# A four-layer sequence kernel: third block's units as one pipeline of eight, and the ends of both expert mixtures moved beside their batches

## The chip, the cores and the metric

One core of a Trainium2 chip. The metric is the device time of one execution in microseconds (us), lower is better; each kernel is given by the median of its runs. Engines are named as in the profile: PE (TensorE, matmul), PEld (its weight load), DVE (VectorE), ACT (ScalarE), POOL (GpSimd), SP (SyncE, which here only issues DMAs).

## The reference

The input is 8 batches of 512 tokens with 128 channels (f32). Eight layers follow each other on the residual stream:

```python
x = x + L0_attn(layernorm(x)); x = x + L0_ffn(layernorm(x))
x = x + L1_attn(layernorm(x)); x = x + L1_ffn(layernorm(x))
x = x + L2_attn(layernorm(x)); x = x + L2_ffn(layernorm(x))
x = x + L3_attn(layernorm(x)); x = x + L3_ffn(layernorm(x))
```

The layers that matter here:

```python
def L1_ffn(x):                       # "units" and mixture 1
    y = ln(x + mha(x)) * g1 + be1    # 4 heads of 32, sequences of 64, 8 experts, top 1
    idx = argmax(y @ Wg.T)
    return ln(y + (relu(y @ W1[idx] + b1[idx]) @ W2[idx] + b2[idx])) * g2 + be2

def L2_attn(x):                      # state space layer: 256 inner channels, 16 states
    h = exp(delta * A) * h + (delta * xs) * Bp ;  y = sum(h * Cp)   # a scan over 512 tokens
    return (y + xs * D) * silu(z) @ W_out

def L2_ffn(x):                       # mixture 2: top 2 of 8 experts
    out = sum of the two weighted expert outputs
    return ln(out) + x

def L3_attn(x):                      # 16 heads of 8, full 512x512 scores
    return softmax(q k^T * scale) v Wo
```

## The kernel before

The residual stream lives in SBUF as tiles of 128 tokens by 128 channels, four tiles (NT) to a batch. The program is a sequence of stages, each with an all-engine barrier at its end: attention 0, mixture 0, attention 1, the units (L1_ffn up to the routing), mixture 1's expert blocks, the state space layer, routing 2, mixture 2's expert blocks, attention 3, and the last layer.

Inside a stage the order of each engine's work is written out by hand. A lane is a generator that yields a due time ahead of each step; `take_turns` (L155) merges the lanes of an engine, smallest due time first, into one program:

```python
due = [[next(p), n, p] for n, p in enumerate(programs)]
while due:
    first = min(due, key=lambda d: (d[0], d[1]))
    mark = next(first[2], None)
```

The engines then run their programs in that order, each step waiting on semaphores; the due times say nothing else. Newer stages run lanes directly (`run_lanes`, L231). The units still run in the older form: `round_of` (L932) with `plan_b` makes two streams, each with four units one after the other, the second offset by `OFFSET_B` = 22 of a written stage length of 40. A unit is 64 positions of all 8 sequences, 512 tokens. `mha` (L1269) normalises it on DVE with the inverse deviation from POOL (`norm_vector`, `norm_gpsimd`), turns it on PE, projects q, k, v, writes the scores of four heads to four banks, subtracts the maxima and sums on whole 128x2048 tiles (L1304, L1305, L1309), exponentiates on ACT (L1347), turns the weights (L1387), copies them (L1350), multiplies by the values (L1393), projects (L1402), normalises again and adds g1 and be1 on DVE (L1326, L1327). `router` (L1179) turns the result, works out the logits (L1197), the mask and each token's slot (L1205 to L1237), and POOL scatters the rows to memory with four indirect DMAs (L1244). A unit's router runs beside the start of the next unit of its stream. Each stream has one of two groups of four PSUM banks.

`blocks_all` (L1408) then runs the experts over the sorted rows and writes them back. A block loads w_c (L927, the state space weights) and a block `prepare` works out two tables from them (L2265, L2270).

`mamba_all` (L1636) first finishes mixture 1: `vector_ends` (L1700) and `gpsimd_ends` (L1723) read back each batch, add (L1706), take statistics (L1708, L1711), wait for POOL's rstd (L1727 to L1734), scale (L1716), multiply by g2 and add (L1719, L1721). All eight batches' ends are due at 1, 8, 15 ... Then batch by batch come a norm (L1743), projections, a polynomial for the softplus (L1756 to L1777, DVE), and the scan: for each of 16 states one product of 1024 elements (L1682) and two scans (L1697) on DVE, with the decay on ACT (L1848), the weighing by C on POOL (L1803) and the sum on PE (L1925).

Attention 3 (`attention_all`) first finishes mixture 2: for each batch ACT weighs the first expert's rows (L527), DVE adds the weighted second (L495), takes statistics (L499, L502) and scales (L507) after POOL's rstd (L519), and adds (L510). All eight are due every 7 written us around the first batches' own start; the tables Qs and Ks of four slots are cleared by DVE (L542, L543):

```python
def mixed_at(b):
    return begin(0) - 14.0 + 7.0 * b
```

The batch's own norm (L452), turn, projections (L850), the split into bf16 parts on ACT and POOL (L582, L586) and its placement by DMAs (L713) follow; then the core goes over all scores: maxima from a first product (L740, L421), then scores again (L763), exponentials (L611), values (L791).

Of the kernel before, what the change touches and what calls it, by code (L numbers as in the profile page):

```python
# [21 lines left out]
P = 128  # L22
# [149 lines left out]
def build(nc, x, pa, pb, pc, pd, pk, pkb, w1e, w2e, unused, out):  # L172
    top = ExitStack()
    with top:
# [16 lines left out]
        scattered, emptied = Tally(top.enter_context(nc.semaphore("scattered"))), Tally(top.enter_context(nc.semaphore("emptied")))  # L191
        back = [Tally(top.enter_context(nc.semaphore(f"back_{i}"))) for i in range(4)]
# [145 lines left out]
        def attention_all(tag, xres, w, scale, slot, causal=False, corners=False, swapped=None, double=None, bo=None,  # L338
# [4 lines left out]
            with ExitStack() as ctx:  # L343
# [140 lines left out]
                def mixed_at(b):  # L484
                    return begin(0) - 14.0 + 7.0 * b

                def vector_mixed(dve):

                    link = links["vector"]
                    for b in range(B):  # L490
                        g, other = mixed_in[:, 0, b % 4], mixed_in[:, 1, b % 4]
                        yield mixed_at(b) + 1.5
# [7 lines left out]
                        link(dve, i)  # L500
                        for j in range(NT):
                            i = dve.bn_aggr(mom2[:, b % 2, j, :], stats2[:, b % 2, j, :])  # L502
                        i.then_inc(S("mixed_moments"), 1)
                        yield mixed_at(b) + 6.0
# [7 lines left out]
                def gpsimd_mixed(gp):  # L512
                    for b in range(B):
                        yield mixed_at(b) + 4.5
# [3 lines left out]
                        links["gpsimd"](gp, gp.tensor_scalar(small2[:, b % 2, 0], mom2[:, b % 2, :, 1], EPS, None, ALU.add))  # L518
                        gp.tensor_tensor(small2[:, b % 2, 1], small2[:, b % 2, 0], mhalf[:, :],  # L519
                                         ALU.pow).then_inc(S("mixed_rstd"), 1)  # L520

                def scalar_mixed(act):
                    for b in range(B):
                        yield mixed_at(b)
                        act.wait_ge(S("mixed_loaded_%d" % b), 32)
                        for j in range(NT):
                            i = act.activation(mixed_in[:, 0, b % 4, j, :], mixed_in[:, 0, b % 4, j, :], ACT.Identity,  # L527
# [392 lines left out]
        def load_weights(pairs):  # L920
            def body(block):
                @block.sync
                def _(sp):
# [5 lines left out]
                    sp.wait_ge(load_sem, loads[0])  # L929
            stage_block(body)  # L930
# [248 lines left out]
        def router(wb, hold, run, counted, slots):  # L1179
# [3 lines left out]
            def route(st, room, n):  # L1183
                bank, link, m = banks[:, st.index], st.chain["vector"], n // 2
                h2T = room([P, T])
                best, eq, first, pos = room([P, NT]), room([P, NT, E8]), room([P, NT]), room([P, NT, E8])
# [63 lines left out]
            def last(st, n):  # L1250
# [11 lines left out]
                def gpsimd(gp):  # L1262
                    yield from parts["gpsimd"](gp, 8.0)
# [1190 lines left out]
```

## Time and profile before

| | us |
|---|---|
| median of 3 runs | 3426.71 (3421.91 to 3429.63) |
| the profiled execution | 3426.09 |
| its span | 3424.3 |
| units (1274.3 to 1585.7) | 311.4 |
| load of w_c and `prepare` (1698.1 to 1706.3) | 8.2 |
| state space stage up to the first scan (1706.3 to 1787.1) | 80.8 |
| scan (1787.1 to 2456.9) | 669.8 |
| attention 3 up to the first scores (2776.6 to 2893.7) | 117.1 |
| core of attention 3 (2893.7 to 3290) | 396.3 |

The profiled execution is one of the program on the chip; its span is 1.8 us shorter than its time. Busy shares over the whole span are PE 73%, DVE 67%, ACT 43%, POOL 31%, with a mean granted TensorE clock of 0.827; as the stages have different limits, each is read by itself, in the table of windows. A row of that table gives the stretch and its length, then for each engine its busy time and in brackets the number of its instructions, then the granted clock as a share of full speed, the busy share of the DMA engines and GB/s. A row of the timeline gives start, duration, engine, line, operation, output and inputs, how many instructions stand in the row, and in brackets the engine's idle time ahead of it and what ended it.

### The profile page before, as it was taken

Reading aid. Unit: us, or ns where it says so; the run is one execution under the profiler, and the core shown is the slowest. Engines: PE = TensorE matmul, PEld = TensorE weight load, DVE = VectorE, ACT = ScalarE, POOL = GpSimd, SP = SyncE. Lnnn points to the kernel's source line nnn. Section 1 sums busy time; section 2 is a strip of 40 time slices with the busy share of each in tenths; the row PEclk is TensorE's granted clock in tenths of the full one; section 3 lists DMA queues with packets and bytes.
Section 4 is the critical chain, followed back from the end, with each engine's and each line's share of the span. In section 5 each row is a group of like instructions: output and inputs, shape, how many; then the busy total and the mean of one; then the engine's idle time right before and its main releaser. Section 6 shows DMA issues by size and latency. Waiting matters only on the chain. (4 is left out here: it accounts for less than half of the span.)

```text
span 3424.3 us, 48844 instructions
## 1 busy us (share of the span) xinstructions
PE 2483.7 (73%) x17446; PEld 1249.4 (36%) x17454; DVE 2288.6 (67%) x4575; ACT 1471.0 (43%) x2775; POOL 1075.4 (31%) x1118
## 2 busy tenths in 40 slices
PE   3999987884888865665627777777524934999986
PEld 1333334452444434544612222222214931333334
DVE  4888868774677645453278888888642247888854
ACT  1777761110555541111324444444311212777751
POOL 3223104332221101222335555555573422111001
PEclk9999997775899976666867877778857965999998
DMA  5111100001111201004720000000015932111100
GB/s 162 31 38 30 28 1 0 1 0 22 39 36 33 45 21 26 14 16 133 248 69 0 1 0 0 0 0 0 2 36 178 308 125 45 33 25 39 20 4 22
DMA packets 129299, 157.00 MB, mean 46 GB/s; under 512 B 18016, under 2 KB 110432, under 8 KB 128448
## 3 DMA queue, kind: packets, MB, share of 16 engines
q1 hardware_dynamic: 119392, 139.91, 15.3%
q0 software_dynamic: 6592, 13.56, 1.1%
q8 instruction: 139, 2.28, 0.3%
q14 instruction: 104, 0.85, 0.1%
q10 hardware_dynamic: 3072, 0.40, 0.1%
HBM read 95.56 MB, written 25.59 MB: 35 GB/s over the span
## 5 line engine op out<-in xcount | busy, mean ns | idle before, releaser
L421 DVE TENSOR_REDUCE a_mx<-banks 128x1 f32<-128x512 f32 (+3 forms) x1536 | 882.3, 618 | 251.6 <-PE banks L740 121.6
L611 ACT ACTIVATE a_prob<-banks 128x512 f32<-128x512 f32 (+3 forms) x1536 | 773.2, 545 | 364.7 <-PE banks L773 147.0
L763 PE MATMUL banks<-a_Qs,a_Ks 64*128 64x512 bf16 (+3 forms) x1536 | 508.2, 365 | 48.0 <-ACT a_prob L611 40.7
L740 PE MATMUL banks<-a_Ks,a_Qs 63*128 63x512 bf16 (+3 forms) x1536 | 498.4, 372 | 31.5 <-DVE a_mx L421 17.7
L791 PE MATMUL banks<-a_prob,a_vaug 128*32 128x256 f32 (+2 forms) x5632 | 444.3, 388 | 0.7 <-ACT a_prob L611 0.5
L1803 POOL TENSOR_TENSOR m_hc<-m_h,m_cs 128x512 f32<-128x512 f32 x256 | 330.6, 1307 | 280.2 <-DVE m_h L1697 280.1
L1925 PE MATMUL banks<-m_hc,kc 128*128 128x512 f32 x512 | 336.8, 756 | 108.6 <-POOL m_hc L1803 89.0
L1697 DVE TENSOR_TENSOR_SCAN m_h<-banks,m_u 128x512 f32<-128x512 f32 x256 | 301.5, 1209 | 0.0
L1848 ACT ACTIVATE banks<-m_dt,acoef 128x512 f32<-128x512 f32 x256 | 175.8, 690 | 282.0 <-DVE m_h L1697 281.7
L740 PEld LDWEIGHTS banks<-a_Ks,a_Qs 63*128 63x128 bf16 x1536 | 126.2, 94 | 386.1 <-DVE a_mx L421 196.9
L1682 DVE TENSOR_TENSOR m_u<-m_dtx,banks 128x1024 f32<-128x1024 f32 x128 | 155.4, 1214 | 95.2 <-PE banks L1906 92.6
L763 PEld LDWEIGHTS banks<-a_Qs,a_Ks 64*128 64x128 bf16 x1536 | 139.2, 93 | 188.1 <-ACT a_prob L611 151.5
L1925 PEld LDWEIGHTS banks<-m_hc,kc 128*128 128x128 f32 x512 | 101.5, 225 | 275.4 <-POOL m_hc L1803 201.7
L791 PEld LDWEIGHTS banks<-a_prob,a_vaug 128*32 128x32 f32 x5632 | 111.9, 109 | 138.3 <-issue 111.7
L329 PE MATMUL banks<-kc,a_h 128*128 128x128 f32 x96 | 18.5, 323 | 168.3 <-POOL a_h L572 168.3
L557 POOL TENSOR_SCALAR a_small<-a_mom 128x4 f32<-128x4 f32 x24 | 5.5, 231 | 412.0 <-DVE a_mom L455 412.0
L1024 POOL TENSOR_TENSOR a_room<-a_room 128x512 f32<-128x512 f32 x72 | 96.8, 1359 | 109.0 <-ACT a_room L1036 108.5
L582 POOL TENSOR_TENSOR a_r<-a_q,a_parts 128x1024 f32<-128x1024 f32 x24 | 51.1, 2131 | 217.2 <-ACT a_parts L661 186.7
L1500 POOL DMA_INDIRECT rows_back<-c_ob,c_yb x71 | 68.2, 960 | 110.2 <-DVE c_ob L1565 109.9
L749 PE MATMUL banks<-kb 64*128 64x64 bf16 x512 | 97.6, 200 | 0.0
L1541 ACT ACTIVATE c_hb<-banks 128x512 f32<-128x512 f32 x71 | 42.4, 597 | 125.0 <-PE banks L1519 76.8
L1053 PE MATMUL banks<-a_hT,w_a 128*128 128x512 f32 x144 | 93.9, 766 | 2.2 <-ACT a_room L1036 2.2
(402 smaller groups left out, 4617.7 us busy)
## 6 DMA issues: line engine op xcount, KB each, us to landing
c_wbuf<-in_w2e SPq DMA_DIRECT2D x71, 512.0 KB
b_wbuf<-in_w1e SPq DMA_DIRECT2D x39, 578.0 KB
a_Ks<-a_parts SPq DMA_DIRECT2D x288, 64.0 KB
a_Qs<-a_parts SPq DMA_DIRECT2D x288, 64.0 KB
rows_in<-in_unused SPq DMA_DIRECT2D x1, 4579.5 KB, 16.8
c_yb<-rows_in SPq DMA_DIRECT2D x71, 64.5 KB
a_mixed_in<-rows_back SPq DMA_DIRECT2D x16, 256.0 KB, 3.2
a_Qs<-a_negm ACTq DMA_DIRECT2D x192, 2.0 KB
```

Of the source, the lines that this page charges most:

```text
L421: dve.tensor_reduce(mx[:, g % 2, col:col + 1], M[:, k % 3, 0:keys[j]], AX.X, ALU.max).then_inc(S("max_read"), 1)
L611: act.activation(prob[:, n % 8, first_query[kt]:T], Sc[:, n % 2, first_query[kt]:T], ACT.Exp, scale=scale).then_inc(S("exped"), 1)
L740: i = pe.matmul(M[:, k % 3, 0:keys[j]], Qs[lo:lo + LAST, b % 4, pair, j * P:(j + 1) * P], Ks[lo:lo + LAST, b % 4, pair, 0:keys[j]], start= ...
L749: pe.matmul(M[:, k % 3, q:q + HALF], tri_table("maxL0", lo), tri_table("maxR0", lo), start=False, stop=False)
L763: i = pe.matmul(Sc[:, n % 2, q0:T], Ks[lo:lo + HALF, b % 4, pair, kt * P:(kt + 1) * P], Qs[lo:lo + HALF, b % 4, pair, q0:T], start=True, s ...
L791: i = pe.matmul(V[32 * hl:32 * hl + 32, g % 2, q0:q1], vaug[:, b % 3, kt, g % NG * GH + hl, :], prob[:, (4 * a + hl) % 8, q0:q1], start=kt ...
L1024: gp.tensor_tensor(hid[:, c, :], relu[:, c % 2, :], relu[:, c % 2, :], ALU.mult).then_inc(S("squared"), 1)
L1682: dve.tensor_tensor(u[:, k % 3], dtx[:, b % 2], Bs.unsqueeze(1).broadcast_to([P, NCH, T]), ALU.mult).then_inc(S("u_ready"), 1)
L1697: dve.tensor_tensor_scan(h[:, n % 4, :], A[:, c, :], u[:, (k - 1) % 3, c, :], 0.0, ALU.mult, ALU.add).then_inc(S("scanned"), 1)
L1803: gp.tensor_tensor(hc[:, n % 6, :], h[:, n % 4, :], cs[:, k % 4, :], ALU.mult).then_inc(S("weighed"), 1)
L1848: act.activation(A[:, c, :], dt[:, b % 2, c, :], ACT.Exp, scale=acoef[:, c * DS + k % DS:c * DS + k % DS + 1]).then_inc(S("decayed"), 1)
L1925: pe.matmul(Y[:, c, :], ident, hc[:, (NCH * k + c) % 6, :], start=n == 0, stop=n == DS - 1, skip_group_check=True).then_inc(S("summed"), 1)
```

## The change

Four parts. (1) `units_all` takes the place of `router`, `mha` and `plan_b`: all eight units are lanes of one pipeline with a written step of 17; the softmax goes head by head (maximum on DVE, exponential with the maximum as bias on ACT, turn on PE, copy on ACT, values on PE), the sum comes from a column of ones beside v, the eleven other matmul results of a unit share two PSUM banks in the order of `MARKS`, and bo, g1 and be1 are applied on POOL. (2) w_c is loaded by the block that loads w_b, behind it in the queue, and mixture 1's SP waits for it; `prepare` becomes the first step of `mamba_all`. (3) The ends of mixture 1 for batches 4 to 7 are due 14 and 9 ahead of their own batch, with g2 and the last addition on POOL; those of 0 to 3 stay at the start with the second half of one behind the first half of the next. (4) The ends of mixture 2 for batches 2 to 7 are due 24 ahead of their own batch, with weighing, scaling and addition on POOL; the first two slots of Qs and Ks are cleared ahead of the first ends.

The diff, cut to its core (`MARKS` and the lanes of `units_all` with their due times; the waits on buffers of the unit two before are left out):

```diff
-        def load_weights(pairs):
+        def load_weights(pairs, ahead=()):
...
                     sp.wait_ge(load_sem, loads[0])
+                    for tensor, src in ahead:
+                        ahead_loaded.add(sp.dma_start(tensor[:, :], src))
...
+                UNIT = 17.0
+                MARKS = {"y": 6.0, "q": 8.5, "k": 10.0, "v": 11.5, "av0": 22.5, "av1": 26.5, "o": 30.0, "out": 32.5,
+                         "hold": 43.0, "logits": 45.5, "counts": 48.5}
+                def M_of(name, n):
+                    return M[:, uses[name, n] % 2, :]
...
+                def vector_pre(dve, n):
+                    t, r = begin(n), n % 2
                     yield t
+                    dve.wait_ge(S("x_loaded_%d" % n), 16 * SB)
...
+                    yield t + 4.0
+                    dve.wait_ge(S("rstd"), n + 1)
...
+                    yield t + 12.8
+                    wait_written(dve, "v", n)
...
+                def vector_core(dve, n):
+                    for head in range(SH):
+                        yield t + 16.5 + 1.2 * head
+                        dve.wait_ge(S("scored"), n + 1)
...
+                        link(dve, dve.tensor_reduce(mx[:, r, head], Sc[:, head, :].rearrange("p (j k) -> p j k", j=NT), AX.X, ALU.max))
...
+                def vector_post(dve, n):
+                        yield t + (25.7, 29.0)[pair]
...
+                    yield t + 31.5
+                    wait_written(dve, "o", n)
...
+                    yield t + 34.0
+                    wait_written(dve, "out", n)
...
+                    yield t + 38.0
+                    dve.wait_ge(S("rstd2"), n + 1)
...
+                def vector_route(dve, n):
+                    yield t + 46.5
+                    wait_written(dve, "logits", n)
...
+                    yield t + 49.8
+                    wait_written(dve, "counts", n)
...
+                def gpsimd_unit(gp, n):
+                    yield from norm(gp, t + 2.3, 0, n, "moments", "rstd")
+                    yield t + 5.5
...
+                    gp.tensor_tensor(base[:, r], y[:, r], rep(wb("bo")), ALU.add).then_inc(S("base_ready"), 1)
+                    yield from norm(gp, t + 36.3, 1, n, "moments2", "rstd2")
+                    yield t + 39.5
...
+                    chain(gp, gp.tensor_tensor(h[:, r], h[:, r], rep(wb("g1")), ALU.mult))
+                    gp.tensor_tensor(hold[:, n, :, 0:C], h[:, r], rep(wb("be1")), ALU.add).then_inc(S("held"), 1)
+                    yield t + 51.5
+                    gp.wait_ge(S("slotted"), n + 1)
...
+                def scalar_unit(act, n):
+                    yield t + 7.4
...
+                        yield t + 9.3 + 1.5 * i
...
+                        yield t + 17.6 + 2.0 * head
...
+                        yield t + 20.3 + 2.0 * head
...
+                    yield t + 44.3
...
+                def tensor_heads(pe, n):
+                        yield t + 19.5 + 2.0 * head
...
+                def tensor_values(pe, n):
+                        yield t + MARKS[name] + 2.0 * (head % 2)
...
                 def sync_blocks(sp):
                     yield 0.5
+                    sp.wait_ge(ahead_loaded.sem, ahead_loaded.n)
...
+                def end_at(b):
+                    return (1.0 + 7.0 * b, 6.0 + 10.5 * (b > 0) + 7.0 * b - 7.0 * (b > 0)) if b < 4 else (begin(b) - 14.0, begin(b) - 9.0)
...
+                    if b < 4:
+                        dve.wait_ge(S("end_scaled"), b + 1)
                         link(dve, dve.tensor_tensor(g, g, rep(wc("g2")), ALU.mult))
...
+                    if b >= 4:
+                        yield late + 1.3
+                        gp.wait_ge(S("end_scaled"), b + 1)
+                        gp.tensor_tensor(g, g, rep(wc("g2")), ALU.mult).then_inc(S("end_weighed"), 1)
...
+                        gp.tensor_tensor(xres[:, b], g, xres[:, b], ALU.add).then_inc(S("x_ready"), 1)
...
                 def mixed_at(b):
-                    return begin(0) - 14.0 + 7.0 * b
+                    return begin(0) - 14.0 + 7.0 * b if b < 2 else begin(b) - 24.0
...
+                        if b >= 2:
+                            yield mixed_at(b)
...
+                                i = gp.tensor_scalar(g[:, j, :], g[:, j, :], mixed[1][:, b, 0, j:j + 1], None, ALU.mult)
...
-                        yield begin(0) - 15.0 + 0.1 * b if b < 4 else mixed_at(b - 4) + 8.0
+                        yield begin(0) - 25.0 + 0.1 * b if b < 4 else mixed_at(b) - 20.0
...
-                        yield begin(0) + (0.5 if n < 2 else 21.0)
+                        yield begin(0) + (21.0 if n >= 2 else -20.0 if mixed else 0.5)
```

## Rows read from the trace of the kernel before

**Rows 1.** Busy time of each engine in five stretches, granted clock, DMA share (table of windows).

```profile
core 0: us, PE busy (x) PEld busy (x) DVE busy (x) ACT busy (x) POOL busy (x), PEclk, DMA share, GB/s
1274.30:1585.70 311.40, 173.48 (x1048) 142.80 (x1056) 149.37 (x370) 40.21 (x32) 64.42 (x96) 0.63 0.08 21
1698.10:1706.30 8.20, 0.00 (x0) 0.00 (x0) 1.31 (x2) 0.23 (x1) 0.00 (x0) 0.50 0.43 159
1787.10:2456.90 669.80, 508.69 (x1116) 185.51 (x1116) 563.06 (x539) 328.63 (x514) 375.54 (x298) 0.81 0.00 0
2087.60:2119.90 32.30, 21.58 (x30) 4.98 (x28) 31.99 (x27) 11.80 (x19) 15.51 (x11) 0.60 0.00 1
2893.70:3290.00 396.30, 377.99 (x3270) 129.75 (x3270) 337.84 (x638) 310.13 (x567) 48.25 (x60) 0.99 0.14 27
```

**Rows 2.** Timeline, DVE: the first statistics of the units.

```profile
1279.44 0.87 DVE L307 BATCH_NORM_STATS2 b_stats<-xall 128x6 f32<-128x128 f32 x4 [4.79 <-DMA xall<-x]
```

**Rows 3.** Timeline, DVE and ACT: start of the state space stage.

```profile
1734.24 0.84 DVE L1743 BATCH_NORM_STATS2 m_stats<-xres_c 128x6 f32<-128x128 f32 x4
...
1757.30 0.59 ACT L1888 ACTIVATE m_G<-banks 96x512 bf16<-96x512 f32 x1
...
1764.98 0.68 DVE L1756 TENSOR_TENSOR m_rest<-banks,m_G 96x512 f32<-96x512 f32 x1
```

**Rows 4.** Timeline, DVE: the scale of an end, twice; by source line, POOL's addition.

```profile
1755.58 2.06 DVE L1716 TENSOR_SCALAR m_back_in<-m_back_in,m_mom,m_small 128x128 f32<-128x128 f32 x4 [1.48 <-POOL m_small L1734]
1762.49 1.11 DVE L1716 TENSOR_SCALAR m_back_in<-m_back_in,m_mom,m_small 128x128 f32<-128x128 f32 x4 [1.47 <-POOL m_small L1734]
...
L1727 POOL TENSOR_TENSOR xres_c<-xres_c,w_c x8: 1252/1264/1761, 1711.6 to 1755.5; 128x512 f32<-128x512 f32 x8
```

**Rows 5.** Timeline, SP and DVE: start of attention 3.

```profile
2776.64 13.59 SPq L537 DMA_DIRECT2D a_mixed_in<-rows_back  x10
...
2783.51 1.14 DVE L495 SCALAR_TENSOR_TENSOR a_mixed_in<-a_mixed_in,weights 128x128 f32<-128x128 f32 x4 [17.12 <-ACT a_mixed_in L527]
...
2794.90 0.87 DVE L452 BATCH_NORM_STATS2 a_stats<-xres_c 128x6 f32<-128x128 f32 x4
...
2796.56 1.76 DVE L542 MEMSET a_Qs<- 128x2048 uint32 x1 [0.38 <-issue]
...
2808.93 1.01 DVE L495 SCALAR_TENSOR_TENSOR a_mixed_in<-a_mixed_in,weights 128x128 f32<-128x128 f32 x4
...
2863.28 0.84 DVE L452 BATCH_NORM_STATS2 a_stats<-xres_c 128x6 f32<-128x128 f32 x4
```

**Rows 6.** Timeline, DVE beside POOL in attention 3; costliest lines, the scan's mean.

```profile
2825.96 3.00 DVE L495 SCALAR_TENSOR_TENSOR a_mixed_in<-a_mixed_in,weights 128x128 f32<-128x128 f32 x4
...
2826.62 2.19 POOL L586 TENSOR_TENSOR a_parts<-a_r,a_parts 128x1024 bf16<-128x1024 f32 x1 [1.23 <-ACT a_parts L665]
...
L1697 DVE TENSOR_TENSOR_SCAN m_h<-banks,m_u 128x512 f32<-128x512 f32 x256 | 301.5, 1209 | 0.0
```

**Rows 7.** POOL's costliest lines in the units.

```profile
L1244 POOL DMA_INDIRECT rows_in<-hold,slots x32 | 32.0, 999 | 109.5 <-DVE slots L1237 102.2 <-issue 7.3
L324 POOL TENSOR_TENSOR b_rstd<-b_veps,mhalf 128x4 f32<-128x4 f32 x16 | 16.6, 1040 | 1.3
```

**Rows 8.** Timeline, PE in the units at both levels; PE's lines there, the scores.

```profile
1285.42 2.08 PE L1362 MATMUL banks<-b_hT,w_b 128*128 128x512 f32 x2 [0.78 <-DVE b_hT L1296]
...
1343.38 1.02 PE L1362 MATMUL banks<-b_hT,w_b 128*128 128x512 f32 x2
...
1346.20 3.76 PE L1393 MATMUL banks<-b_room 128*128 128x32 f32 x32
...
1569.61 1.09 PE L329 MATMUL banks<-kc,hold 128*128 128x128 f32 x4 [6.32 <-DVE hold L1327]
...
L1379 PE MATMUL banks<-b_room 32*128 32x128 f32 x256 | 11.8, 334 | 0.0
L1376 PE MATMUL banks<-kb 128*128 128x512 bf16 x24 | 9.2, 506 | 2.1 <-DVE b_room L1301 1.1 <-issue 0.9
```

More of the change, by code:

```diff
@@ L1176, in experts, with unit_rows @@
             return tensor, scalar, vector, down_at(E8 - 1) + 4.6
[L1179 to L1186, printed above, removed]
-                mask, slot = room([P, NT, E8], BF16), room([P, NT])
-                row = [P, NT, E8]
-                S = st.signals("route_", absent=Signals.ONCE)
-                def tensor_logits(pe, t):
+        def unit_rows(xall, t, n):
+            v = t.rearrange("(s i j l) c -> s l i j c", s=SB, i=T // 64, j=NT)
+            return [(xall[s * 16:(s + 1) * 16, n, :, 0:C], v[s, :, n, :, :]) for s in range(SB)]
@@ new lines, in tensor_post @@
+                def tensor_post(pe, n):
+                    t, r = begin(n), n % 2
+                    yield t + MARKS["o"]
+                    wait_free(pe, "o", n)
+                    wait_read(pe, "av0", n)
+                    wait_read(pe, "av1", n)
+                    written(turn(pe, o[:, r], M_of("o", n)), "o", n)
+                    yield t + MARKS["out"]
+                    wait_free(pe, "out", n)
+                    wait_read(pe, "o", n)
+                    for j in range(NT):
+                        i = pe.matmul(M_of("out", n)[:, j * P:(j + 1) * P], oT[:, r, j * P:(j + 1) * P], wb("wo"),
+                                      start=True, stop=True)
+                    written(i, "out", n)
+                    yield t + MARKS["hold"]
+                    wait_free(pe, "hold", n)
+                    pe.wait_ge(S("held"), n + 1)
+                    written(turn(pe, hold[:, n, :, 0:C], M_of("hold", n)), "hold", n)
+                    yield t + MARKS["logits"]
+                    wait_free(pe, "logits", n)
+                    wait_read(pe, "hold", n)
+                    for j in range(NT):
+                        i = pe.matmul(M_of("logits", n)[:, j * E8:(j + 1) * E8], h2T[:, r, j * P:(j + 1) * P], wb("wg"),
+                                      start=True, stop=True)
+                    written(i, "logits", n)
+                    yield t + MARKS["counts"]
+                    wait_free(pe, "counts", n)
+                    pe.wait_ge(S("masked"), n + 1)
+                    own, held = mask.rearrange("p t e -> p (t e)"), M_of("counts", n)
+                    pe.matmul(held[:, 0:NT * E8], kb("prefix"), own, start=True, stop=False, skip_group_check=True)
@@ new lines, in tensor_post, with all_lanes @@
+                    written(i, "counts", n)
+                def all_lanes(name, eng):
+                    parts = {"vector": (vector_pre, vector_core, vector_post, vector_route), "gpsimd": (gpsimd_unit,),
+                             "scalar": (scalar_unit,), "tensor": (tensor_unit, tensor_heads, tensor_values, tensor_post)}
+                    if name == "sync":
+                        return [sync_loads(eng), sync_hold(eng)]
+                    own = [vector_set(eng)] if name == "vector" else []
+                    return own + [part(eng, n) for n in range(B) for part in parts[name]]
@@ L1579, in blocks_all @@
                 run_lanes(all_lanes)
[L1581 to L1584 removed]
         run_counts = sb(top, "run_counts", [P, 2, E8])
+        w_c = sb(top, "w_c", [P, width(PACK_C)])
         with ExitStack() as ctx:
@@ L1634, in build @@
+            load_weights([(w_b, pb)], [(w_c, pc)])
+            units_all(x1, x2, wb, run_counts[:, 0])
             blocks_all("b_", BLOCKS_1, ACT.Relu, w1e, run_counts[:, 0], True)
```

589 lines of the change are left out of this document (311 added, 278 removed).

## The prediction

> **What bounds the kernel now.** I read the span by stage first (the table of windows), then each touched stage as a timeline, then its costliest lines. The columns of [rows 1] show three kinds of stage. In the window of the eight units (1274.3 to 1585.7) no engine is full: PE is busy 173.48 of 311.40 us, DVE 149.37, POOL 64.42, at a granted clock of 0.63. That is latency: a unit is one chain of steps, only two units are in flight, and each engine waits for the next link; 38.9 us go per unit (311.4 / 8). The scan (1787.1 to 2456.9) is DVE's (563.06 of 669.80), and where the next batch's polynomial is worked out (2087.6 to 2119.9) DVE is full: 31.99 of 32.30. The core of the last attention (2893.7 to 3290) is PE's and nearly DVE's: 377.99 and 337.84 of 396.30. Between the stages stand lead-ins in which one engine works and the rest wait. So steps taken out of a lead-in are worth their length, and the same steps put into the scan or the core cost what DVE spends on them.
>
> **The load of w_c and `prepare`.** Now a block for the load and one for `prepare` stand between mixture 1 and the state space stage: 8.2 us [rows 1]. Both go: the load is queued on SP behind w_b, ahead of unit 0's rows, `prepare` (some 1.4 us on DVE) becomes the first thing DVE does while its rows arrive. **-8.2.** The transfer may delay unit 0's rows, which arrive 5.1 us into the stage [rows 2]: 0 to +4, I take +0.5 (unit 0's rows are small). SP's new wait for it ahead of mixture 1's blocks finds it done some 300 us before.
>
> **The start of the state space stage.** DVE finishes an end (statistics, scale, two additions) for each of eight batches before it scans. Batch 0's own statistics come at 1734.24, behind four ends, and `rest` at 1764.98 behind all eight, though its input was ready when ACT ended at 1757.30 + 0.59 = 1757.9 [rows 3]. Now only ends 0 to 3 stand there, and the wait for POOL's rstd in each is filled with the next end's first half: four times some 1.5 us less two turns of order, 3.5 us; `rest` gains 1764.98 - 1757.9 = 7.1. **-10.6.**
>
> **The price in the scan.** Ends 4 to 7 come to 14 written us before their batch, which falls into the full stretch. DVE's part of one is an addition (0.68, as `rest` in [rows 3]), statistics (0.84, as batch 0's there, and some 0.4 to gather them) and the scale: 1.11 alone, 2.06 when POOL works beside it (the same four instructions, two rows) [rows 4]. With handoffs 3.1 to 4.2 each, four of them 12.4 to 17; POOL is busy 375.54 of 669.80 there [rows 1], so I take the upper end, 16.5, and 1 more for norms late behind POOL. POOL's three 512-wide operations (1.26 each [rows 4]) and rstd are some 5 us per end and lie in its idle time; the waits that they bring (for the scale, for the end before) hold the weighing of h behind them on POOL, and if the cover is gone the scan waits with it, up to +10 more. +17.5 against -8.2, -10.1 and -0.5: **together about -1, bounds -10 and +10.**
>
> **The start of the last attention.** DVE takes mixed 0 at 2783.51 when its rows have come, is done with two at 2794.90 (5.7 each), then clears Q and K of two slots until 2808.93, and batch 1's statistics stand at 2863.28 behind mixed 2 to 6 and two more clears [rows 5]. In the new order two clears run while the rows travel (2776.8 to 2789.3, 12.5 us for two), mixed 0 and 1 to 2800.7, batch 0's statistics to 2802.0, then its scale, projection and vaug to some 2817, clears 2 and 3 to 2830, and then batch 1's statistics, not behind mixed 2 to 6: 2863.28 - 2830 = **-33.2** for all that follows. Next in line are then batch 0's Q and K parts on SP, which must have landed for the first maxima; batch 0's projection is no longer behind the clears that end at 2808.93, so I estimate them some 9 us earlier than now, about when the maxima want them. SP's loads of mixed 4 to 7 wait for buffers that came free a batch before and hold nothing behind them.
>
> **The price in the core.** Six batches' ends move into it, of each DVE keeps the weighted addition (4 x some 0.29) and the statistics: 1.14 + 0.87 [rows 5] and 0.4, 2.4 us. Beside POOL the same weighted addition took 3.00 (POOL was in its 1024-wide pass of 2.19) [rows 6], so 4.3. DVE has 58 us of slack in 396, in gaps for PE's next maximum: from 1 us each (hidden) to 4.3, 6 to 26 in all; I take **+15**, the row without POOL's full price, as POOL is busy only 48.25 of 396.30. POOL's new work, some 6 us for each of six batches (two passes over four tiles, rstd, an addition), has that idle time as its cover; without it the weighted addition waits, and with it the maxima behind it on DVE. Net for this stage **-18** (-8 to -27).
>
> **The units.** Now the eight units follow one another at a written step of 17. What the step will be is a loop over engine orders. From one unit's counts I follow the merged order of due times: five small DVE steps 1.1; four scatters on POOL at 0.999 with 0.30 (7.3 / 24) between, 4.9; two rstd behind them, 1.04 each and their handoffs, 3.3 [rows 7]; h's scale 1.1; two POOL additions 2.6, beside which DVE's y scale runs slowly, done at 13.0. From there PE alternates with ACT and DVE over two banks that eleven uses per unit share: five turns, q, k, v, two value steps, logits, scores, counts. At the high level (2.4 GHz) q costs 1.02, a value step 3.76 / 4 = 0.94, a turn about 0.6, logits 0.9, scores about 2.0, counts 0.25: 11.1 us. ACT and DVE reads between add 5.7. That is **29.8 a unit**. At the low level (1.2 GHz) q costs 2.08 and a turn 1.09; scores' mean over the stage is (9.2 + 11.8) / 8 = 2.6, so I take 2.0 and 3.3; in all some 9.5 more, of which 0.8 may hide beside the reads: **38.5** [rows 8]. PE would be busy some 60% of the time, and it is 56% now at a granted 0.63, between the levels; the same q took 2.08 at 1285.42 behind a PE that had waited, and 1.02 at 1343.38 straight behind a run of other matmuls. I take **33**. With it: rows 5.5, first scores 13.3 later, two short periods of 25 and 31.5 while the pipeline fills, five of 33, and 45.5 from the last scores through value, projection, norms, routing and scatter: 286, against 307.4 to the last scatter now (311.4 less a barrier of some 4). **-21.6**; a period counts 8.5 times, so 259 at 29.8 and 333 at 38.5. What goes away besides (the whole-unit subtraction and the sums) shortens a chain already counted.
>
> **Sum** against the profiled execution, 3426.1 (span 3424.3): -21.6 - 1 - 18 = -40.6, **3385**. The median of the runs shown is 0.6 above the profiled execution, which I leave out.
>
> **A rule against it.** The scale of four tiles took 1.11 alone and 2.06 beside POOL [rows 4], while the scan averages 1.209 over a stage with POOL over half busy [rows 6]. The Trainium skill, "GPSIMD Engine Reference", sections "4.1 Engine selection" and "8. Key points", says that two-input elementwise work belongs on VectorE, GpSimd being about half as fast, and that the two share their SBUF interfaces. By that rule every addition moved to POOL also taxes DVE. This trace agrees for the scale and an addition (0.68 on DVE, 1.26 on POOL) and not for the scan.
>
> **Rivals.**
> *New POOL work taxes DVE.* Ends in scan and core then cost their upper bounds and POOL's lateness: +10 and +11, some 5 more in the units: 3411. For: the two slow rows. Against: the scan's mean, and the core's idle POOL.
> *The high level throughout the units.* Gaps shrink, PE keeps at it; period 29.8, -48: 3359.
> *The pipeline near its written step.* If the handoffs that I put in series overlap, the period is about 21 and, with fill and drain as above, the stage 5.5 + 13.3 + 7 x 21 + 45.5 = 211: 3311. Against: POOL's part alone, in its order and with DVE between, takes 12 of it before PE's turn begins.
> *The low level throughout, slower.* Two shared banks make PE wait for a read after nearly every step; PE stays at 1.2 GHz and the period is above 38.5. Eight units in flight then buy nothing over two: the pipeline doesn't do what it says. At 40: 345.5, +38, less 19: 3445. The change breaks even at a period of 37.8 and is slower by 0.2% from 38.6. For: 0.63 now. Against: more work per us than now.
>
> **How the numbers follow.** Forecast 3370 to 3402 (period 31 to 35, or the bounds of the other parts): 0.48. High level, 3359: 0.20. POOL's tax, 3411: 0.12. Low level, 3445: 0.12. Near the written step, 3311: 0.08. The last two, 0.20, are outside the range, which runs from 3330 (3359, less 9 each for the lower bounds of scan and core, less 11 for a period of 28.5) to 3425 (the tax with a period of 34.7). A measurement of this kernel tells about 0.2%, 6.9 us, from no change. Faster by more: 0.48 + 0.20 + 0.08 + two thirds of 0.12 = 0.84; the rest of the tax, 0.04, within it; the low level, 0.12, slower.
>
> **What would show it.** Right: scores of successive units some 33 us apart, granted clock near 0.8 there; the first step of the state space stage right behind mixture 1; `rest` next to ACT's end; batch 1's statistics in the last attention some 54 us after its first DMA instead of 87; the full stretch of the scan longer by 3 to 4 us for each of four batches. Wrong: units 39 us apart at a clock below 0.6; POOL as the releaser of DVE or PE in the scan; maxima waiting in the core behind weighted additions of 3 us; or batch 1 in the last attention held by the landing of K and Q, by which the 33 us would shrink.

## The result and the profile after

The changed kernel takes 3416.19 us at the median (19 runs, 3397.21 to 3422.93) against 3425.09 for the kernel before in the same comparison: a ratio of 0.997, 95% interval 0.9957 to 0.9982. It is faster by some 9 us where 40 were forecast. The profiled execution has a span of 3414.4 us, 9.9 less than before.

The same stretches as in [rows 1], by the table of windows of the changed kernel (the load block is gone): the units, the scan, the stretch with the next batch's polynomial, and the core of the last attention.

```profile
core 0: us, PE busy (x) PEld busy (x) DVE busy (x) ACT busy (x) POOL busy (x), PEclk, DMA share, GB/s
1277.80:1569.60 291.80, 188.08 (x1048) 150.16 (x1056) 112.44 (x396) 73.39 (x192) 78.38 (x88) 0.61 0.10 27
1755.00:2456.40 701.40, 520.56 (x1116) 192.68 (x1116) 578.80 (x591) 328.54 (x514) 396.56 (x318) 0.78 0.00 0
2063.60:2105.70 42.10, 26.48 (x36) 6.72 (x35) 39.29 (x44) 14.28 (x22) 24.99 (x19) 0.57 0.00 0
2865.80:3280.70 414.90, 383.62 (x3280) 129.68 (x3279) 355.30 (x698) 311.84 (x569) 88.35 (x115) 0.97 0.17 30
```

The units fell from 311.4 to 291.8 with the granted clock where it was (0.61 against 0.63). The core grew from 396.3 to 414.9, and the scan from 669.8 to 701.4, the largest loss of all stages. In the stretch of the polynomial DVE, which was full before (31.99 of 32.30), now works 39.29 us and idles 2.8: there is more work in it, and a wait as well.

The lead-ins came out at about the forecast sizes. In the timeline of DVE and ACT at the start of the state space stage, `rest` (L1902, L1756 before) is released by ACT now, as against [rows 3], after 20.33 us in which DVE had nothing to do:

```profile
1732.20 0.59 ACT L2036 ACTIVATE m_G<-banks 96x512 bf16<-96x512 f32 x1
...
1732.83 0.69 DVE L1902 TENSOR_TENSOR m_rest<-banks,m_G 96x512 f32<-96x512 f32 x1 [20.33 <-ACT m_G L2036]
...
1754.95 1.22 DVE L1813 TENSOR_TENSOR_SCAN m_h<-banks,m_u 128x512 f32<-128x512 f32 x1
```

From the stage's first DMA (1683.84) to the first scan (1754.95) it is 71.1 us, 80.8 before. In the last attention, whose first DMA stands at 2780.27, the clears, both ends and batch 1's statistics follow each other as worked out, 53.2 us after that DMA instead of 86.6 [rows 5]:

```profile
2780.78 1.76 DVE L564 MEMSET a_Qs<- 128x2048 uint32 x1 [10.73 <-PEq L255]
...
2793.15 1.01 DVE L496 SCALAR_TENSOR_TENSOR a_mixed_in<-a_mixed_in,weights 128x128 f32<-128x128 f32 x4
...
2804.40 0.87 DVE L453 BATCH_NORM_STATS2 a_stats<-xres_c 128x6 f32<-128x128 f32 x4
...
2833.42 0.81 DVE L453 BATCH_NORM_STATS2 a_stats<-xres_c 128x6 f32<-128x128 f32 x4
...
2842.64 0.69 DVE L422 TENSOR_REDUCE a_mx<-banks 128x1 f32<-128x512 f32 x1 [8.00 <-PE banks L762]
```

The first maximum (L422) comes at 2842.64, 62.4 after the first DMA; it was 96.2.

What the scan lost is seen in one batch's end. Timeline of DVE, POOL and PE in the changed kernel; L1837 to L1852 are DVE's part of the end, L1876 and L1880 POOL's, L1974 POOL's product of dt and x, L1949 the weighing of h, L2073 its sum on PE, L1923 a subtraction of bf16 parts behind the polynomial, L1798 the next step's product, which waits for PE's spread (L2054):

```profile
2083.56 0.87 DVE L1837 TENSOR_TENSOR m_back_in<-m_back_in,m_hold_in 128x512 f32<-128x512 f32 x1
2084.47 0.87 DVE L1842 BATCH_NORM_STATS2 m_stats<-m_back_in 128x6 f32<-128x128 f32 x4
2085.38 0.38 DVE L1847 BATCH_NORM_AGGREGATE m_mom<-m_stats 128x2 f32<-128x6 f32 x4
...
2091.41 0.68 DVE L1923 TENSOR_TENSOR m_G<-m_rest,m_mid 32x512 bf16<-32x512 f32 x1
2092.12 1.22 DVE L1798 TENSOR_TENSOR m_u<-m_dtx,banks 128x1024 f32<-128x1024 f32 x1
2093.33 4.09 DVE L1852 TENSOR_SCALAR m_back_in<-m_back_in,m_mom,m_small 128x128 f32<-128x128 f32 x4
2097.35 2.33 DVE L1813 TENSOR_TENSOR_SCAN m_h<-banks,m_u 128x512 f32<-128x512 f32 x2
...
2105.64 1.22 DVE L1798 TENSOR_TENSOR m_u<-m_dtx,banks 128x1024 f32<-128x1024 f32 x1 [2.61 <-PE banks L2054]
...
2092.26 1.04 POOL L1872 TENSOR_TENSOR m_small<-m_small,mhalf 128x4 f32<-128x4 f32 x1
2093.27 2.34 POOL L1974 TENSOR_TENSOR m_dtx<-m_dt,m_xs 128x1024 f32<-128x1024 f32 x1
...
2097.50 1.26 POOL L1876 TENSOR_TENSOR m_back_in<-m_back_in,w_c 128x512 f32<-128x512 f32 x1 [0.67 <-DVE m_back_in L1852]
2098.84 1.26 POOL L1880 TENSOR_TENSOR xres_c<-m_back_in,xres_c 128x512 f32<-128x512 f32 x1
2100.07 4.94 POOL L1949 TENSOR_TENSOR m_hc<-m_h,m_cs 128x512 f32<-128x512 f32 x4
...
2096.88 2.07 PE L2073 MATMUL banks<-m_hc,kc 128*128 128x512 f32 x2 [3.39 <-POOL m_hc L1949]
```

The scale (L1852) was due between the product and the two scans of a step. It starts 0.06 us after POOL's product of dt and x and takes 4.09 us; alone it took 1.11 [rows 4]. The scans behind it start at 2097.35, POOL meanwhile finds one weighing to do and then, from 2097.50, the two operations of the end instead of the next weighings. Those come at 2100.07, PE's sums behind them, and the product at 2105.64 has waited 2.61 us for PE. The four batches with such an end are 95.8, 96.0, 93.8 and 91.3 us behind the one before (from one start of L1923 to the next), where 86.4 to 87.9 was usual in the kernel before.

By stage, in the pair of profiles: units with their load -19.0 (316.4 to 297.4, from w_b's DMA to mixture 1's first), mixture 1 with the load block -6.4, start of the state space stage -9.7, scan +31.6 (669.8 to 701.4, to the last addition to the residual stream; from the first scan to the last 657.6 to 689.1), start of the last attention -33.8, its core +20.1. That is -17.2. The rest, +7.3, stands in stages whose code is the same: they differ by as much between any two profiles (mixture 2 took 177.5 to 184.2 us in the profiles of this study, the three stages ahead of the units 1266.5 to 1282.4), so one pair can't say more.

### The profile page after: what moved, and what is told of

Same layout as the page of the kernel before. It is cut to its first block and busy times, and to the rows that moved or that the text cites. A ratio compares the mean times of both kernels' runs of the same rounds, so it can differ in the third digit from the quotient of the medians.

```text
span 3414.4 us, 49243 instructions
## 1 busy us (share of the span) xinstructions
PE 2524.0 (74%) x17446; PEld 1269.1 (37%) x17454; DVE 2234.6 (65%) x4562; ACT 1497.3 (44%) x2911; POOL 1138.9 (33%) x1172
## 3 DMA queue, kind: packets, MB, share of 16 engines
q1 hardware_dynamic: 119248, 139.91, 15.7%
## 5 line engine op out<-in xcount | busy, mean ns | idle before, releaser
L422 DVE TENSOR_REDUCE a_mx<-banks 128x1 f32<-128x512 f32 (+3 forms) x1536 | 882.6, 618 | 253.3 <-PE banks L762 123.1
L2073 PE MATMUL banks<-m_hc,kc 128*128 128x512 f32 x512 | 340.5, 765 | 118.5 <-POOL m_hc L1949 99.5
L1949 POOL TENSOR_TENSOR m_hc<-m_h,m_cs 128x512 f32<-128x512 f32 x256 | 327.9, 1297 | 287.0 <-DVE m_h L1813 274.7
L1798 DVE TENSOR_TENSOR m_u<-m_dtx,banks 128x1024 f32<-128x1024 f32 x128 | 155.3, 1213 | 104.6 <-PE banks L2054 102.0
L2073 PEld LDWEIGHTS banks<-m_hc,kc 128*128 128x128 f32 x512 | 104.5, 230 | 286.8 <-POOL m_hc L1949 209.5
L1986 ACT ACTIVATE m_cs<-banks 128x512 f32<-128x512 f32 x128 | 74.8, 585 | 52.5 <-PE banks L2058 52.3
## 6 DMA issues: line engine op xcount, KB each, us to landing
rows_in<-in_unused SPq DMA_DIRECT2D x1, 4579.5 KB, 16.7
```

The costliest lines, as they stand in the source:

```text
L422: dve.tensor_reduce(mx[:, g % 2, col:col + 1], M[:, k % 3, 0:keys[j]], AX.X, ALU.max).then_inc(S("max_read"), 1)
L1798: dve.tensor_tensor(u[:, k % 3], dtx[:, b % 2], Bs.unsqueeze(1).broadcast_to([P, NCH, T]), ALU.mult).then_inc(S("u_ready"), 1)
L1949: gp.tensor_tensor(hc[:, n % 6, :], h[:, n % 4, :], cs[:, k % 4, :], ALU.mult).then_inc(S("weighed"), 1)
L2073: pe.matmul(Y[:, c, :], ident, hc[:, (NCH * k + c) % 6, :], start=n == 0, stop=n == DS - 1, skip_group_check=True).then_inc(S("summed"), 1)
```

## The experiments

Each run is told with its edit, what was expected, and the median and ratio to the kernel before, and its stages from its own profile (taken as in the paragraph above, the scan from the first scan to the last, as in the expectations). The first four are edits of the changed kernel.

**All ends of mixture 1 back at the start.**

```diff
-(...) if b < 4 else (begin(b) - 14.0, begin(b) - 9.0)
+(...) if b < 8 else (begin(b) - 14.0, begin(b) - 9.0)
-                    if b < 4:
+                    if b < 8:
...
-                    if b >= 4:
+                    if b >= 8:
```

> All eight ends of mixture 1 back at the start of the state space stage, the rest of the change kept. Theory (the moved ends cost the scan 31.5 us: 657.6 before, 689.1 after, first scan to last): the scan is back at 656 to 660, the lead-in from the stage's first DMA to the first scan grows from 71.2 to 77 to 81, so the whole is 21 to 26 us faster than the changed kernel, about 3392. Rival (the scan is slower for another reason, the clock of PE or the weights loaded ahead): the scan stays at 680 or more and the whole is slower by the lead-in, about 3424.

3383.99 us, ratio 0.9874 (0.9847 to 0.9902): 32 us faster than the changed kernel. The scan is back at 660.2, at the upper end of what was expected. The lead-in did not grow, and there the expectation missed: 71.2 us. Timeline of DVE and ACT of this kernel:

```profile
1729.41 0.59 ACT L2036 ACTIVATE m_G<-banks 96x512 bf16<-96x512 f32 x1
...
1728.35 1.11 DVE L1852 TENSOR_SCALAR m_back_in<-m_back_in,m_mom,m_small 128x128 f32<-128x128 f32 x4
...
1730.21 0.69 DVE L1859 TENSOR_TENSOR xres_c<-m_back_in,xres_c 128x512 f32<-128x512 f32 x1
1730.82 0.68 DVE L1902 TENSOR_TENSOR m_rest<-banks,m_G 96x512 f32<-96x512 f32 x1
```

ACT is done at 1730.00 and `rest` starts at 1730.82: all eight ends fit into the time in which DVE would have waited for ACT. Moving four of them had bought nothing, and cost some 29 us.

**Ends 4 to 7 in another place of the scan.**

```diff
-(begin(b) - 14.0, begin(b) - 9.0)
+(begin(b) - 30.7, begin(b) - 29.5)
```

(with POOL's parts due 0.5 and 1.5 behind these instead of 0.2 and 1.3.)

> Ends 4 to 7 stay in the scan, but are due 30.7 and 29.5 written us ahead of their batch, where DVE idles 6.3 us and POOL 7.3 us for PE's projection of the batch before, so that no scale stands beside POOL's pass over dt and x and POOL's two additions are not ahead of the weighing of h. Theory (the place is what costs: the scale blocked behind POOL and the weighing held by two additions): the scan falls from 689.1 to 658 to 666, DVE's scale takes about 1.1 to 2.1 instead of 4.1, the whole is 23 to 31 us faster, about 3388. Rival (any DVE work in a scan bound by DVE costs its length): the scan falls only to 672 to 678 and the whole by 11 to 17.

3393.90 us, 0.9907 (0.9881 to 0.9932), 22 us faster than the changed kernel, just under the 23 to 31 expected; the scan takes 661.3. The lines of DVE over the scan, the changed kernel first, then this one (busy time and mean, then idle time ahead and its releasers):

```profile
L1798 DVE TENSOR_TENSOR m_u<-m_dtx,banks 128x1024 f32<-128x1024 f32 x127 | 154.1, 1213 | 102.3 <-PE banks L2054 102.0
...
L1852 DVE TENSOR_SCALAR m_back_in<-m_back_in,m_mom,m_small 128x128 f32<-128x128 f32 x16 | 16.4, 1082 | 0.0
```

```profile
L1798 DVE TENSOR_TENSOR m_u<-m_dtx,banks 128x1024 f32<-128x1024 f32 x128 | 155.1, 1212 | 72.8 <-PE banks L2054 70.2 <-POOL m_dtx L1974 2.3
...
L1852 DVE TENSOR_SCALAR m_back_in<-m_back_in,m_mom,m_small 128x128 f32<-128x128 f32 x16 | 4.5, 341 | 10.0 <-POOL m_small L1872 10.0
```

Sixteen pieces of the scale take 4.5 us instead of 16.4, and the product's wait for PE falls from 102.0 to 70.2: the ends, and their wait of 10.0 for rstd, now lie in that wait. Where an end stands decides, not that DVE works on it; the rival's 672 is excluded.

**Ends of mixture 2 due earlier.**

```diff
-begin(b) - 24.0
+begin(b) - 31.0
```

> The ends of mixture 2 in the last attention are due 31 instead of 24 written us ahead of their batch, away from POOL's second pass over the bf16 parts. Theory (half of the price is POOL's tax: the weighted addition took 2.32 beside that pass and 1.13 once without): the weighted addition is at 1.1 to 1.4, the spacing of batches falls from 56.2 to 53.5 to 55.2, the whole is 6 to 16 us faster. Rival (DVE has no slack, so its own 2.4 us cost their length wherever they stand, and the tax hides in a wait for PE): spacing 56 or more, the whole within 3 us.

3392.71 us, 0.9901 (0.9874 to 0.9929), 23 us faster than the changed kernel, more than the 6 to 16 expected. The weighted addition (L496) shows it, the changed kernel first (DVE and POOL), then this one:

```profile
2905.23 2.32 DVE L496 SCALAR_TENSOR_TENSOR a_mixed_in<-a_mixed_in,weights 128x128 f32<-128x128 f32 x4
...
2904.14 2.13 POOL L608 TENSOR_TENSOR a_parts<-a_r,a_parts 128x1024 bf16<-128x1024 f32 x1 [1.07 <-ACT a_parts L687]
```

```profile
2889.34 1.13 DVE L496 SCALAR_TENSOR_TENSOR a_mixed_in<-a_mixed_in,weights 128x128 f32<-128x128 f32 x4
```

Batches follow at 52.7 to 53.0 us (from one batch's statistics, L453, to the next, once the core runs) instead of 56.0 to 56.5 (52.4 before), the core takes 411.9 us instead of 430.0 from first to last maximum. That is more than POOL's tax of 1.2 per batch: the rest of the end is hidden too, in DVE's waits for PE, which fell to 46.4 us in all ahead of its maxima, from 62.5 in the changed kernel. Only 2 us of the price are left.

**POOL's scatters later.**

```diff
-                    yield t + 51.5
+                    yield t + 57.0
```

> In the units POOL's four scatters of a unit are due behind the norms and additions of the next ones (57 instead of 51.5). Theory (the period is the loop through POOL: counts, slots, scatters, rstd, scale, two additions, turn): the second rstd no longer waits 2.4 us for the scatters, the steady period falls from 33.8 to 30 to 32, the stage by 12 to 20, the whole by as much. Rival (the period is PE's own chain at its low clock, POOL has slack): the period stays at 33 to 34 and the whole within 4 us.

3414.25 us, 0.9970 (0.9955 to 0.9986): no different from the changed kernel, as the rival has it. The period alternates between some 32.6 and 35.5, at a granted clock of 0.59. The scatters are not on the loop: DVE's statistics and three maxima stand beside them, and with the scatters gone the scale of y starts only some 0.6 us sooner behind counts. The rival's reason, PE's own chain, is not shown by this run; the early norm below speaks against it.

**Two of these together:** all ends of mixture 1 at the start (three places as above), mixture 2's earlier.

```diff
-(...) if b < 4 else (begin(b) - 14.0, begin(b) - 9.0)
+(...) if b < 8 else (begin(b) - 14.0, begin(b) - 9.0)
-begin(b) - 24.0
+begin(b) - 31.0
```

> The changed kernel with all eight ends of mixture 1 at the start in the interleaved order and the ends of mixture 2 due 31 ahead. Theory (the two prices stand in stages apart and add): scan, first to last, 654 to 658 as with the first edit alone, core of the last attention 410 to 414 as with the second alone, the whole 3361 to 3369, 14 to 23 us below the first edit alone. Rival (part of the second gain was a quieter run): the core falls, but the whole stays above 3375.

3363.17 us, 0.9829 (0.9814 to 0.9845). Scan 656.3, core 411.8: the prices add.

**Without any moved end:** the first edit, and the lanes of mixture 2's ends on all engines, with their loads and the clears, as in the kernel before.

```diff
-(...) if b < 4 else (begin(b) - 14.0, begin(b) - 9.0)
+(...) if b < 8 else (begin(b) - 14.0, begin(b) - 9.0)
...
-return begin(0) - 14.0 + 7.0 * b if b < 2 else begin(b) - 24.0
+return begin(0) - 14.0 + 7.0 * b
```

> The ends of both mixtures back at the starts of their stages (those of mixture 1 in the interleaved order), so that of the change the units, the load ahead and the order of the ends are left. Theory (moving the ends of mixture 2 gains 33.8 us ahead of the first maxima and loses 20 to 22 in the core): 96 us from the stage's first DMA to its first maximum and a core of 409 to 411, so the whole is 9 to 13 us slower than with the first edit alone, 3392 to 3397. Rival (the late first maxima are hidden by the core's own fill): the whole within 4 us of the first edit alone.

3390.52 us, 0.9912 (0.9897 to 0.9927), 6.5 slower than the first edit alone by the medians, 13 by the two ratios, so the 9 to 13 expected is not told from somewhat less; by its profile 94.8 to the first maximum and a core of 408.9, against 63.1 and 432.2, so 8.4. Moving mixture 2's ends is worth its lead-in, once the price in the core is off (3363.17 above against 3390.52). How much of the lead-in is the ends' and how much the clears' new place, no run separates.

**The kernel before, with only the order of its ends changed:** the change's lanes of one end each, with `b < 8`, and on POOL the same.

```diff
-return [vector_scan(eng), vector_ends(eng)] + [vector_batch(eng, b) for b in range(B)]
+return [vector_scan(eng)] + [part(eng, b) for b in range(B) for part in (vector_end, vector_batch)]
```

> The kernel before, with only the order of mixture 1's ends changed: all eight stay at the start, but the first half of an end stands ahead of the second half of the one before. Theory (what shortened the start of the state space stage is this order, which fills DVE's wait for POOL's rstd, and not that four ends left it): first DMA to first scan falls from 80.8 to 71 to 74, all other stages as before, the whole 7 to 10 us faster than the kernel before. Rival (fewer ends, or w_c loaded ahead): 79 to 81, no change of the whole.

3412.25 us, 0.9968 (0.9955 to 0.9981). The lead-in is 71.0. So the whole gain at the start of the state space stage is the order: the first half of the next end stands where DVE waited 1.48 us for rstd [rows 4].

**The second half of an end later** (an edit of the changed kernel).

```diff
-(begin(b) - 14.0, begin(b) - 9.0)
+(begin(b) - 14.0, begin(b) - 7.0)
```

> The changed kernel with the second half of ends 4 to 7 due 7 instead of 9 ahead of their batch, so that the scale stands behind two scans and not beside POOL's pass over dt and x, while POOL's two additions still stand among the weighings. Theory (both the blocked scale and the additions cost): the scale takes 1.1 to 2.1 instead of 4.1, the spacing of batches 5 and 6 falls from 96 to 92 to 94, the scan from 689 to 676 to 682 and the whole by 7 to 13. Rival (the additions ahead of the weighing are the whole price, the scale's block stands beside a wait that would be there anyway): spacing within 1 us, the whole within 4.

3396.97 us, 0.9934 (0.9918 to 0.9949); the scan falls to 672.4 and the whole by 19, both further than expected, though the scale still takes 4.10. Timeline of DVE and POOL of this kernel:

```profile
2087.18 2.33 DVE L1813 TENSOR_TENSOR_SCAN m_h<-banks,m_u 128x512 f32<-128x512 f32 x2
2089.43 4.10 DVE L1852 TENSOR_SCALAR m_back_in<-m_back_in,m_mom,m_small 128x128 f32<-128x128 f32 x4
2093.45 1.21 DVE L1798 TENSOR_TENSOR m_u<-m_dtx,banks 128x1024 f32<-128x1024 f32 x1
...
2087.19 2.34 POOL L1974 TENSOR_TENSOR m_dtx<-m_dt,m_xs 128x1024 f32<-128x1024 f32 x1
2089.49 3.70 POOL L1949 TENSOR_TENSOR m_hc<-m_h,m_cs 128x512 f32<-128x512 f32 x3
2093.61 1.27 POOL L1876 TENSOR_TENSOR m_back_in<-m_back_in,w_c 128x512 f32<-128x512 f32 x1 [0.42 <-DVE m_back_in L1852]
```

The scale now stands behind the two scans, beside three weighings (3.70), and is as slow as beside the product of dt and x: the expectation's account of the block by that one operation was too narrow, the weighings do it too. But POOL has its weighings to do meanwhile, so the sums, the spread and the next product are not held: the products wait 90.4 us in all, 92.8 in the kernel before and 102.3 in the changed one. Of the 31.5 us, 16.7 (689.1 to 672.4) came from the place of this second half, ahead of two scans. The edit moves the scale and POOL's two operations together, so which of them held the ring more, no run tells.

**The first norm of a unit earlier,** on top of the two edits together.

```diff
-                    yield t
+                    yield t - 8.0
...
-                    yield t + 4.0
+                    yield t - 5.5
...
-                    yield from norm(gp, t + 2.3, 0, n, "moments", "rstd")
+                    yield from norm(gp, t - 6.8, 0, n, "moments", "rstd")
```

> Both earlier edits together (3363), and in the units the first norm of a unit (statistics, rstd, scale to y) due 8 to 9.5 earlier, where DVE waits for the values' matmuls, so that y is ready when PE comes to its turn. Theory (the period is one loop over all engines, in which PE's 4.1 us of waiting for y stand; the late scatters showed that POOL's scatters alone don't set it, since DVE's own queue of statistics and maxima stands beside them): the period falls from 33.8 to 29 to 32, the stage by 10 to 28, the whole to 3337 to 3353. Rival (PE's own chain at the low level sets the period, a wait taken away comes back at the hold turn or the weights' turns): 33 to 34.5, the whole within 6 us of 3363.

3342.11 us, 0.9751 (0.9727 to 0.9776), the fastest here. The period is 29.4 to 32.8 once the pipeline is filled. The lines of PE in the units, with the two edits alone and then with the norm early:

```profile
L330 PE MATMUL banks<-kc,u_y 128*128 128x128 f32 x32 | 8.7, 427 | 32.5 <-DVE u_y L1306 32.5
...
L1500 PE MATMUL banks<-kc,u_prob 128*128 128x128 f32 x128 | 33.5, 413 | 40.3 <-ACT u_prob L1443 40.3
```

```profile
L330 PE MATMUL banks<-kc,u_y 128*128 128x128 f32 x32 | 8.8, 430 | 19.7 <-DVE u_y L1306 19.7
...
L1500 PE MATMUL banks<-kc,u_prob 128*128 128x128 f32 x128 | 33.5, 413 | 33.1 <-ACT u_prob L1443 33.1
```

Of PE's 32.5 us of waiting for y, 20.1 stand ahead of the first unit, and these stay (19.7). The 12.4 between the units are gone, 1.6 to 2.4 a unit (the 4.1 of the expectation had spread the first unit's wait over all eight), and did not come back at the other turns: the wait for the weights (L1500) fell by 7.2 as well. So the rival's reason, PE's own chain, is excluded. The scale of y, beside POOL's additions before, takes 1.1 us now instead of 2.8.

**And the scatters later as well.**

```diff
-                    yield t + 51.5
+                    yield t + 57.0
```

> As the run with the early norm, and POOL's scatters due behind the norms as well (57 instead of 51.5). Theory (with y off the loop the path through rstd, h's scale, POOL's additions and the hold turn is the longer one, and on it the scatters now count): another 0.5 to 2.5 us per period less than with the early norm alone, the whole 4 to 18 below it. Rival (DVE's maxima stand beside the scatters as they did): within 4 us of the early norm alone.

3342.29 us, 0.9759 (0.9738 to 0.9781): as the early norm alone. The rival holds again.

## Why the prediction was off

*The scan* is the step that failed: "so I take the upper end, 16.5, and 1 more for norms late behind POOL". POOL's operations were put "in its idle time", and the waits that they bring stood only in the bound. The stretch measured +31.6: DVE's work rose by 15.7 (563.06 to 578.80, the rows of the table of windows) and its idle time by 15.9 (106.7 to 122.6). The 1 us taken for waits is the term that was mis-sized: it measured 15.9.

The work came out near its 16.5, and by luck. The scale took 4.09 beside POOL instead of the 2.06 taken for the worst, so the four ends cost 24.9 (0.87, 0.87, 0.38 and 4.09 each). But the scale came to a place where another operation of DVE had stood beside POOL in the kernel before, the subtraction of bf16 parts (L1777, L1923 in the changed kernel). Timeline of DVE and POOL of the kernel before:

```profile
2113.45 2.81 DVE L1777 TENSOR_TENSOR m_G<-m_rest,m_mid 32x512 bf16<-32x512 f32 x1
...
2113.36 2.34 POOL L1828 TENSOR_TENSOR m_dtx<-m_dt,m_xs 128x1024 f32<-128x1024 f32 x1
```

It took 2.81 there in all seven batches; in the changed kernel it takes 0.68 in the four batches where the scale stands in that place, 8.5 us less in all.

The waits are of another kind. The stretch is a ring in which each engine hands on to the next. The scale stood ahead of two scans, and POOL's two operations ahead of the next weighings, and each delay went round the ring: the products waited 102.3 us instead of 92.8 (127 of them in both kernels), the additions to the residual stream, which wait for PE's projection, 11.9 instead of 6.0. With the second half of an end later, the work stays and the waits go, as the scan's row of that run shows (columns as in [rows 1]):

```profile
1753.50:2438.10 684.60, 509.60 (x1116) 187.03 (x1116) 577.98 (x591) 328.69 (x514) 396.88 (x318) 0.80 0.00 0
```

DVE idles 106.6 us there, as in the kernel before, and the stretch is 14.8 longer than in that kernel: DVE's work alone. Put into DVE's waits, as in the second experiment, most of that goes too.

The text had named the waits ("if the cover is gone the scan waits with it, up to +10 more") and had read POOL's cover from a stage-wide busy share (375.54 of 669.80), which says nothing of the 20 us around the end. The rival that it became, new POOL work taxing DVE, was priced at 3411 and given 0.12. The 2.81 of L1777 stood in the trace on that rival's side, and the prediction did not weigh it.

*The core* was undersized by the same reading: +15 taken, +20.1 measured, 18 of it the place. There DVE's work grew by 19.7 (353.66 to 373.39 from the first maximum to the last) and its idle time did not change, so none of the ends was hidden. The row beside POOL (3.00, [rows 6]) was the nearer one after all: the end was due into POOL's second pass, and the addition took 2.32 in five batches of six. That POOL is busy 48 of 396 does not help an operation which is due beside it. By the Trainium skill, "GPSIMD Engine Reference", section "8. Key points", GpSimd shares its SBUF interfaces with VectorE and contends with instructions that have two SBUF inputs or use both ports for one tensor. By the Trainium skill, "VectorE: DVE Perf Modes", section "Mode 2×_2P — use both read ports for one tensor", an operation on a single tensor in SBUF, such as tensor_scalar, can use both read ports. The trace agrees for the weighted addition, which has two inputs in SBUF (1.13 against 2.32), and for the scale, which reads one f32 tensor in SBUF (1.11 against 4.09). The prediction left the condition (two inputs, or both ports) out and counted the scan, 1.209 before and after, against the rule. It is no counterexample: its row reads `m_h<-banks,m_u`, one tensor from PSUM (`banks`) and one from SBUF, and so does the product's. The scan's mean was no evidence for an end's price.

*The start of the state space stage* came out at -9.7 for -10.6, by another way than the text has it: that "only ends 0 to 3 stand there" bought nothing, the order of the halves all of it. With that, moving four ends had no gain to pay for its price.

*The load ahead, the start of the last attention and the units* held: -6.4 for -8.2, -33.8 for -33.2, -19.0 for -21.6. The period was 33.1 to 36.2, 34.0 on average, for 33. The sign named with it, a granted clock near 0.8, did not come: it was 0.60. The 33 lay between a sum at 2.4 GHz (29.8) and one at 1.2 GHz (38.5); at a clock so near the low level that working gives about 37 (an estimate, linear between the two), so the length is in part luck. And the loop that gave it passes through POOL's four scatters in the text, and the late scatters showed that they can go without effect; what the loop passes is DVE's queue and then y. One wrong link stood beside a right one of about the same length. Nor did eight units in flight shorten the steady step much: the scores of the kernel before follow each other at some 28 and 42.5 us in turn, 35.2 on average, against 34.0; the 38.9 of the text spread the stage's start and end over the units. The window of the units lost 19.6 us: the first two spacings gave 7.6 and the five behind them 12.7, three long and two short ones in the kernel before.

*The sum* has a slip of 0.5 (it writes -10.1 and -0.5 for -10.6 and +0.5). The range held the time, the size did not. Whether the 8 us between the stages' -17.2 and the whole's -8.9 are more than the scatter of unchanged stages stays open.

## What to carry to other kernels

Before an operation is moved into a stage that looks as if it had room, write down what runs on every engine in the few us around its new place, and what stands behind it in its own queue; a busy share over the stage is no cover. Before that, see whether it needs to move at all: reordering halves so that one fills the other's wait gave here the whole gain of the move, without its price. A step that is ready long before its due time (here a norm of loaded rows) belongs into the wait of another unit, not at the head of its own.

## What the runs showed of the hardware

DVE's scale of 128x128 f32 pieces took 0.34 us a piece with POOL quiet and 1.08 on average, 2.36 for the first, beside POOL's two-input operations: the first piece lasted as long as POOL's pass (2.34). A subtraction of two f32 tensors of 32x512 in SBUF took 0.68 us, and 2.81 where it started 0.09 us behind such a pass of POOL (2.34). The other way round, an addition of two SBUF tensors on DVE (L1774 of the kernel before, 128x1024) kept its 1.20 us, and POOL's weighing, which started 0.17 us behind it, took 2.16 instead of 1.26. The scan and the product, which read one of their tensors from PSUM, kept their 1.2 us beside POOL. The fastest version moved no more work to POOL: changes of due times, and of a bound that gives two operations of four ends back to DVE, brought 3416 to 3342 us.
